# Start, hand-over to the scan, first expert pairs and last result of an adaLN block rearranged

### Which function is being tuned?

```python
def _layernorm(x, axis=-1, eps=1e-05):
    m = jnp.mean(x, axis=axis, keepdims=True)
    v = jnp.var(x, axis=axis, keepdims=True)
    return (x - m) / jnp.sqrt(v + eps)
...
    def _L0_attn_ref(...):      # x is 8 x 512 x 128, state 16 wide
        xn = (x - mu) / jnp.sqrt(var + LN_EPS) * ln_gamma + ln_beta
        delta = jax.nn.sigmoid(jnp.einsum('btd,ds->bts', xn, w_delta) + b_delta)
        B_t = jnp.einsum('btd,ds->bts', xn, w_in) + b_in
        gate = jax.nn.sigmoid(jnp.einsum('btd,de->bte', xn, w_gate) + b_gate)
        def step(h, inp):
            d_t, b_t = inp
            h_new = jnp.tanh(h * d_t @ A + b_t)
            return (h_new, h_new)
        ...                     # scan over the 512 positions
        y = jnp.swapaxes(jnp.einsum('tbs,se->tbe', hs, C), 0, 1) * gate
        return y + x
    def _L0_ffn_ref(...):       # 4096 tokens, 32 routed and 8 zero experts, top 6
        logits = x @ classifier_weight.T
        scores = jax.nn.softmax(logits, axis=-1)
        _, topk_idx = jax.lax.top_k(scores + e_score_correction_bias[None, :], K)
        ...
        out0 = x * zero_w
        def body(out, xs):
            Wgu, Wd, we = xs
            gate, up = jnp.split(x @ Wgu.T, 2, axis=-1)
            y = jax.nn.silu(gate) * up @ Wd.T
            return (out + we[:, None] * y, None)
        ...
    mod = (_silu(L0_c) @ L0_wmod).reshape(L0_c.shape[0], 6, 1, -1)
    sa, ca, ga, sb, cb, gb = (mod[:, 0], mod[:, 1], mod[:, 2], mod[:, 3], mod[:, 4], mod[:, 5])
    ga = (2 * (ga >= 0) - 1) * jnp.maximum(jnp.abs(ga), 0.25)
    gb = (2 * (gb >= 0) - 1) * jnp.maximum(jnp.abs(gb), 0.25)
    h = _layernorm(x, axis=-1) * (1 + ca) + sa
    x = x + ga * _L0_attn_ref(h, ...)
    h = _layernorm(x, axis=-1) * (1 + cb) + sb
    x = x + gb * _L0_ffn_ref(h, ...)
    return x
```

### What does the change do?

- The positions of a batch are laid out so that one partition holds four rows that lie next to each other in x and out, which makes pieces of 2 KB in place of 512 bytes; the steps of the scan are addressed by place(k) accordingly.
- A row product makes CA1 and SA of two batches at once, four products in all; ScalarE copies all of them. The 1 is added in the multiplication of VectorE. The two products and copies for GA have banks of their own, and ScalarE's copies stand late.
- b_gate is loaded second, and the eight bias operations stand ahead of the first moments.
- VectorE reads the drive out of PSUM before ScalarE's sigmoid reads the same bank, and the second sigmoid is waited for only from the scan's second step.
- There are three early pairs in place of two, the transposition of the first batch's weights is ahead of the fourth pair's up product, and in the first batch Exp is ahead of a high part.
- The last batch's scaling, transposes and addition are done in two halves, and its two stores are issued by SyncE and by ScalarE.

```diff
...
@@ -164,9 +165,9 @@
         v_t = raw_d[:, 1536:2048].rearrange("p (j d) -> p j d", j=NT)
         GROUP = 4
         LEAD = 2
-        EARLY = 2
+        EARLY = 3
         FIRST = 2 * GROUP
-        EARLY_B = (DOWN_B, PREP_B)
+        EARLY_B = (DOWN_B, PREP_B, DOWN_B)
         LAG = 3 + LEAD
         route_own = sb("route_own", [P, GROUP, 512])
         first_w = route_own[:, 0, :].rearrange("p (j e i) -> p j e i", j=NT, e=2)
...
@@ -303,8 +305,8 @@
         out_dma = sem("out_dma")
         HALF = P // 2
-        x_halves = x.rearrange("b (s j h) d -> b h s j d", j=NT, h=2)
-        out_halves = out.rearrange("b (s j h) d -> b h s j d", j=NT, h=2)
+        x_halves = x.rearrange("b (s h j) d -> b h s j d", j=NT, h=2)
+        out_halves = out.rearrange("b (s h j) d -> b h s j d", j=NT, h=2)
         gu_view = gate_up[0:E_R].rearrange("(pair e2) (gu i) h -> e2 gu i pair h", e2=2, gu=2)
         kept_w = nc.dram_tensor("kept_w", [2, E_R + 1, 512], F32, kind="Internal").ap()
         N_SETUP_CONST = 11
...
@@ -353,10 +354,9 @@
         LATE_BANK = (3, 4, 5, 6, 2)
         assert len(SIDE_WORK) - N_IN_SCAN == len(LATE_BANK)
-        def rows_to(k):
-
-            b0 = 4 * ROW_ORDER[k][2]
-            return rows[:, ROW_ORDER[k][0], b0:b0 + 4, :].rearrange("p b d -> p (b d)")
+        def pair_rows(k):
+
+            return rows[:, R_CA1:R_SA + 1, 2 * k:2 * k + 2, :]
         block = ctx.enter_context(nc.Block())
@@ -364,6 +364,7 @@
         @block.sync
         def _(sp):
             sp.dma_start(wmod_sb[:, :], wmod).then_inc(in_wmod, 16)
+            sp.dma_start(bg3[:, :], b_gate.unsqueeze(0).broadcast_to([3, P])).then_inc(in_bg, 16)
             for b in range(B):
                 sp.dma_start(x_all[0:HALF, b, :, :], x_halves[b, 0]).then_inc(in_x[b // 2], 16)
             sp.dma_start(gb_col[:, 0:1], ln_gamma.unsqueeze(1)).then_inc(in_affine, 16)
...
@@ -387,7 +387,7 @@
             def leave(c):
                 sp.wait_ge(out_ready, c + 1)
-                for h in range(2):
+                for h in range(2 if c < B - 1 else 1):
                     sp.dma_start(out_halves[c, h], out_sb[h * HALF:(h + 1) * HALF, :, :]).then_inc(out_dma, 16)
             def spread_weights(n, par):
@@ -454,8 +454,9 @@
             const(g.memset(ones3[:, :], 1.0))
             const(g.memset(h_in0[:, :], 0.0))
             assert made[0] == N_SETUP_CONST + 2
-            const(g.tensor_copy(early_own[:, :].rearrange("p (e n) -> p e n", e=2),
-                                ident[0:E_R + 1, 3:5].unsqueeze(2).broadcast_to([E_R + 1, 2, INNER])))
+            for k in range(1, EARLY):
+                const(g.tensor_copy(early_own[:, k - 1, :].rearrange("p (e n) -> p e n", e=2),
+                                    ident[0:E_R + 1, 1 + 2 * k:3 + 2 * k].unsqueeze(2).broadcast_to([E_R + 1, 2, INNER])))
             def rstd(norm, par, b, before, shape, powed, done, used):
                 pool.wait_ge(before, b + 1)
...
@@ -585,8 +589,14 @@
             def take_rows(k):
                 act.wait_ge(rows_mm, k + 1)
-                add = {"bias": ones_col[:, 0:1]} if ROW_ORDER[k][1] == CA1 else {}
-                a.activation(rows_to(k), bank[:, ROWS_B[k], :], ACT.Identity, **add).then_inc(rows_act, 1)
+                a.activation(pair_rows(k), bank[:, ROWS_B[k], :].rearrange("p (v b d) -> p v b d", v=2, b=2),
+                             ACT.Identity).then_inc(rows_act, 1)
+
+            def take_ga(half):
+
+                act.wait_ge(ga_mm, half + 1)
+                a.activation(rows[:, R_GA, 4 * half:4 * half + 4, :].rearrange("p b d -> p (b d)"), bank[:, GA_B[half], :],
+                             ACT.Identity).then_inc(ga_act, 1)
             def first(b, par):
@@ -609,14 +619,13 @@
                 a.activation(xn_all[:, b, :], bank[:, MISC[par], :], ACT.Identity,
                              bias=gb_col[:, 1:2], scale=gb_col[:, 0:1]).then_inc(xnt_done, 1)
+            take_rows(0)
+            take_rows(1)
             first(0, 0)
             first(1, 1)
-            act.wait_ge(w_pad_done, 1)
             take_rows(2)
+            first(2, 0)
             take_rows(3)
-            first(2, 0)
-            take_rows(4)
-            take_rows(5)
             second(0, 0)
             act.wait_ge(in_affine, 32)
             first(3, 1)
@@ -631,11 +640,14 @@
                 affine(i * 2 + 2, 0)
             second(B - 2, 0)
             affine(B - 3, 1)
+            take_ga(0)
             affine(B - 2, 0)
             affine(B - 1, 1)
+            take_ga(1)
             act.wait_ge(small_done, 1)
             for g in range(GROUPS):
                 act.wait_ge(proj_done, g + 1)
+                act.wait_ge(drive_out, g + 1)
                 a.activation(delta[:, g * T:(g + 1) * T], bank[:, PROJ_B[g], :], ACT.Sigmoid,
                              bias=small_rep[:, S + P:S + P + 1]).then_inc(delta_out, 1)
@@ -643,7 +655,7 @@
             for n in range(SWEEP_STEPS):
                 k = n % SEG_LEN
                 act.wait_ge(step_mm, n + 1)
-                a.activation(H4[:, :, k, :], by_group(bank[:, SCAN[n % 2], 0:COLS]), ACT.Tanh).then_inc(step_h, 1)
+                a.activation(H4[:, :, place(k), :], by_group(bank[:, SCAN[n % 2], 0:COLS]), ACT.Tanh).then_inc(step_h, 1)
                 if n > 0:
                     kind, m = SIDE_WORK[n - 1]
                     act.wait_ge(side_mm, n)
...
@@ -712,6 +724,8 @@
                         prepare_weights(0)
                     if not has_prev and p == 4:
                         prepare_h2(1, 1)
+                    if not has_prev and p == 5:
+                        prepare_exp(1)
                     if not has_next and p == PAIRS - 1:
                         high_part(q - 1, (p - 1) % 4)
                     elif not has_prev and p == 3:
@@ -725,7 +739,7 @@
                         prepare_z(1)
                     if has_next and has_prev and p == 1:
                         prepare_h2(c + 1, 1 - par)
-                    if has_next and p == 5:
+                    if has_next and has_prev and p == 5:
                         prepare_exp(c + 1)
                     if has_next and p == 11:
                         prepare_weights(c + 1)
@@ -742,6 +756,8 @@
             experts(B - 2, 0, True, True, False)
             experts(B - 1, 1, True, False, False)
             high_part(B * PAIRS - 1, (PAIRS - 1) % 4)
+            act.wait_ge(out_ready, B)
+            act.dma_start(out_halves[B - 1, 1], out_sb[HALF:P, :, :]).then_inc(out_dma, 16)
         @block.vector
@@ -775,8 +791,20 @@
                     last = v.bn_aggr(mv[:, norm, par, j, :], source[:, par, j, :])
                 last.then_inc(done, 1)
+            dve.wait_ge(in_bg, 16)
+            chain(v.tensor_copy(bg_part[:, 0, :], bg3[:, :]))
             dve.wait_ge(ct_mm, 1)
             v.tensor_copy(c_silu_t[:, :], bank[:, SETUP_B, 0:B]).then_inc(ct_done, 1)
+            dve.wait_ge(pool_const, N_SETUP_CONST)
+            chain(v.tensor_tensor(bg_rest[:, 0, :], bg3[:, :], bg_part[:, 0, :], ALU.subtract))
+            chain(v.tensor_copy(bg_part[:, 1, :], bg_rest[:, 0, :]))
+            chain(v.tensor_tensor(bg_rest[:, 1, :], bg_rest[:, 0, :], bg_part[:, 1, :], ALU.subtract))
+            v.tensor_copy(bg_part[:, 2, :], bg_rest[:, 1, :])
+            chain(v.tensor_scalar_mul(bg_mix[:, :], bg_part[:, 0, :], ident[0:3, 0:1]))
+            chain(v.scalar_tensor_tensor(out=bg_mix[:, :], in0=bg_part[:, 1, :], scalar=ident[0:3, 1:2], in1=bg_mix[:, :],
+                                         op0=ALU.mult, op1=ALU.add))
+            v.scalar_tensor_tensor(out=bg_rows[:, :], in0=bg_part[:, 2, :], scalar=ident[0:3, 2:3], in1=bg_mix[:, :],
+                                   op0=ALU.mult, op1=ALU.add).then_inc(bg_done, 1)
             dve.wait_ge(in_x[0], 16 * N_X)
             spread(lambda j: x_all[:, 0, j, :], stats1[:, 0], spread1)
             dve.wait_ge(spread1, 1)
@@ -785,13 +813,6 @@
             dve.wait_ge(spread1, 2)
             moments(0, 1, stats1, moments1)
-            def take_rows(k):
-
-                dve.wait_ge(rows_mm, k + 1)
-                v.tensor_scalar_add(rows_to(k), bank[:, ROWS_B[k], :], 1.0 if ROW_ORDER[k][1] == CA1 else 0.0).then_inc(rows_dve, 1)
-
-            take_rows(0)
-            take_rows(1)
             dve.wait_ge(mod_mm, 1)
             raw = bank[:, SETUP_B, GA * B:NMOD * B].rearrange("p (m b) -> p m b", b=B)
             chain(v.tensor_copy(modt[:, GA:NMOD, :], raw))
@@ -812,7 +833,8 @@
                 if has_last:
                     dve.wait_ge(spread2, b)
                 dve.wait_ge(z1_done, b + 1)
-                v.tensor_tensor(h_all[:, b, :, :], h_all[:, b, :, :], row(R_CA1, b), ALU.mult).then_inc(h_chain, 1)
+                v.scalar_tensor_tensor(out=h_all[:, b, :, :], in0=row(R_CA1, b), scalar=1.0, in1=h_all[:, b, :, :],
+                                       op0=ALU.add, op1=ALU.mult).then_inc(h_chain, 1)
                 if has_last:
```

(142 more changed lines are left out.)

### Where does the old version spend its time?

One profiled execution on the slowest core, in us unless ns is written; L12 is line 12 of the kernel. 1 busy time (PEld: TensorE's weight loads), 2 busy tenths in 40 slices (PEclk: granted clock), 3 DMA queues, 4 the chain that ended last, 5 costly groups with the idle time before them and its releaser, 6 DMA issues.

```text
span 391.8 us, 6193 instructions
## 1 busy us (share of the span) xinstructions
PE 369.4 (94%) x1773; PEld 287.4 (73%) x1773; DVE 283.7 (72%) x769; ACT 245.7 (63%) x464; POOL 248.1 (63%) x283
## 2 busy tenths in 40 slices
PE   8566799999989999999999999999999999999994
PEld 5432387866767878887887888788888887888882
DVE  3999467266689869866967696789569866967663
ACT  3798765446656875757575758557764757555451
POOL 4688866523459757856776576658557856666562
PEclk9959999999999999999999999999999999999999
DMA  8991000000496981694189229904981595189301
GB/s 197 173 190 34 1 0 2 2 0 7 144 205 143 201 178 28 157 212 95 35 201 215 42 61 221 208 8 103 220 165 27 135 219 111 34 196 213 75 1 27
DMA packets 33929, 43.93 MB, mean 112 GB/s; under 512 B 2845, under 2 KB 16352, under 8 KB 33896
## 3 DMA queue, kind: packets, MB, share of 16 engines
q1 hardware_dynamic: 31704, 42.50, 52.0%
q10 hardware_dynamic: 2192, 1.05, 1.3%
HBM read 40.90 MB, written 2.64 MB: 111 GB/s over the span
## 4 chain that ended last, share of the span: by engine, by line
PE 80%; DVE 6%; ACT 4%; issue 2%; DMA 1%; POOL 1%; POOLq 0%; SPq 0%; DVEq 0%; ACTq 0%
PE bank L1367 22%; PE bank L1369 21%; PE bank L1368 21%; PE bank L1285 2%; PE bank L1302 2%; PE bank L1259 2%; PE bank L1351 2%; PE bank L1279 1%; PE bank L1264 1%; ACT xn_all L603 1%; PE bank L1184 1%; PE bank L1387 1%; DMA x_all<-kept_w 1%; PE bank L1363 1%; DVE stats L768 1%
## 5 line engine op out<-in xcount | busy, mean ns | idle before, releaser
L549 POOL TENSOR_TENSOR act_lo<-gu_raw,act_hi 128x512 fp32r<-128x512 f32 x127 | 165.2, 1308 | 99.4 <-ACT act_hi L703 93.8
L1069 DVE TENSOR_TENSOR bank<-gu_raw,bank 128x512 f32<-128x512 f32 x126 | 87.0, 691 | 63.4 <-ACT gu_raw L710 36.5
L703 ACT ACTIVATE act_hi<-gu_raw 128x512 fp32r<-128x512 f32 x128 | 80.4, 628 | 56.9 <-DVE gu_raw L1090 53.1
L1367 PE MATMUL bank<-h_hi,w_hi 128*128 128x512 f32 x254 | 103.9, 409 | 2.1 <-ACT gu_raw L710 1.5
L710 ACT ACTIVATE gu_raw<-bank 128x512 f32<-128x512 f32 x128 | 75.4, 590 | 46.2 <-PE bank L1369 45.6
L1369 PE MATMUL bank<-h_hi,w_lo 128*128 128x512 f32 x254 | 100.6, 396 | 0.0
L1368 PE MATMUL bank<-h_lo,w_hi 128*128 128x512 f32 x254 | 100.5, 396 | 0.0
L1367 PEld LDWEIGHTS bank<-h_hi,w_hi 128*128 128x128 f32 x254 | 47.8, 188 | 14.5 <-ACT gu_raw L710 2.1
L1369 PEld LDWEIGHTS bank<-h_hi,w_lo 128*128 128x128 f32 x254 | 47.8, 188 | 11.5
L1368 PEld LDWEIGHTS bank<-h_lo,w_hi 128*128 128x128 f32 x254 | 47.8, 188 | 9.7
L1367 PE MATMUL bank<-act_hi,w_hi 128*128 128x512 f32 x128 | 51.1, 399 | 0.1
(11 more groups left out here) (178 smaller groups left out, 505.0 us busy)
## 6 DMA issues: line engine op xcount, KB each, us to landing
scan_in<-kept_w SPq DMA_DIRECT2D x16, 512.0 KB, 13.0
route_own<-kept_w SPq DMA_DIRECT2D x16, 512.0 KB, 13.6
x_all<-kept_w SPq DMA_DIRECT2D x14, 512.0 KB, 6.0
rows_room<-kept_w SPq DMA_DIRECT2D x14, 512.0 KB, 9.6
gu_raw<-_L_ffn_gate_up_proj_dram SPq DMA_DIRECT2D x4, 512.0 KB, 9.6
rows_room<-kept_w SPq DMA_DIRECT2D x8, 256.0 KB, 7.2
out_dram<-dn_raw SPq DMA_DIRECT2D x16, 128.0 KB, 2.5
x_all<-in_L_attn_x_dram SPq DMA_DIRECT2D x8, 128.0 KB, 4.8
```

Of the source, the lines that this page charges most:

```text
L549: g.tensor_tensor(act_lo[:, p % 4, :], act4[:, p % 4, :], act_hi[:, p % 4, :].bitcast(F32), ALU.subtract).then_inc(lo_done, 1)
L703: a.activation(act_hi[:, slot, :], act4[:, slot, :], ACT.Identity).then_inc(hi_done, 1)
L1069: v.tensor_tensor(bank[:, UP_B[p % 4], :], silu_g[:, q % 3, :], bank[:, UP_B[p % 4], :], ALU.mult).then_inc(gated_done, 1)
L1367: mm(dst, w_hi[:, which, pair, :], hi, start=first, stop=False)
```

### How long did it take before?

| what | before |
|---|---|
| time, median of 3 runs (lowest to highest) | 394.3 us (393.46 to 394.83) |
| time of the profiled execution | 393.84 us |
| its span | 391.8 us |
| TensorE busy | 369.4 us (94%) |
| VectorE busy | 283.7 us (72%) |
| ScalarE busy | 245.7 us (63%) |
| GpSimd busy | 248.1 us (63%) |
| granted TensorE clock, mean | 0.986 |
| eight small VectorE operations of the gate bias (L832 to L848) | 2.0 us, summed |
| VectorE waits for the first x | 1.9 us, until 7.1 us |

### What happened to the run time?

Run time went down by 1.2%.

| what | before | after |
|---|---|---|
| time, median of 4 runs (lowest to highest) | 394.47 us (393.46 to 394.83) | 389.56 us (389.49 to 389.58) |
| ratio to before, 95% interval | | 0.9879 (0.9861 to 0.9898) |
| span of the profiled execution | 391.8 us | 387.7 us |

The account below looks back on a forecast made before the run. TensorE bounds the unchanged expert loop, so only stages around it give time; VectorE and ScalarE together bound the normalisations. Terms 1.8 + 0.5 + 1.1 + 0.9 = 4.3 us, from 394.3 to 390.0 us, range 387.9 to 392.4.

Parts of the forecast that it names:

- the expert stage: First batch of the experts: spreading pair 2 by TensorE removes its wait for weights through DRAM, for one more product: 1.1 us.
- the normalisations: Normalisations, 20 to 35 us, bound by VectorE and ScalarE together: less work on both gives 1.8 of a possible 3.2 us.
- the end: After the last product: scaling, transposes and addition overlap in halves, about 0.6 us; two parallel output issues, perhaps 0.3 us.
- the hand-over to the scan: Between projection and scan: the sigmoid, read after the drive, overlaps the first step's product and tanh: 0.5 us.
- the start: Loading of x: longer rows may bring the first batch some tenths sooner, but bias work fills that gap; counted as nothing.
- The feared way to slower: At the start: bias rows requested behind wmod delay conditioning and first normalisation about 2 us; near 396 us, slower given 0.05.

### Why the time came out where it did

The main cause of the measured 1.2% is the first batch of the experts: 2.41 of the 4.1 us by which the profiled span fell lie between its first product and the transposition for batch 2. And in it the larger part is the order of instructions on ScalarE. The change moves one Exp, of the next batch's routing, ahead of a high part that waits for VectorE, so that its table load falls into this wait: with Exp alone put back behind the high part, that stretch took 39.69 in place of 38.32 us and the kernel 391.02 in place of 389.56 us.

The total of 390.0 us was forecast well, but in part by luck: the expert stage gave 1.3 us more than its term, the normalisations 1.1 us, the end 0.5 us and the hand-over to the scan 0.2 us less, the start gave 0.3 us that was counted at nothing, and these misses nearly cancel.

- **The expert stage was forecast at 1.1 us, for the third early pair, and gave 2.41 us.** The forecast took TensorE's 1.5 us idle between 105 and 110 us for a result of pair 2's wait for its weights from DRAM. That wait is indeed in the chain that leads to the idle time: VectorE waited 2.1 us until 102.4 us for the read, and behind it ScalarE came late to a high part, two table loads of 1.28 us and the Silu that TensorE waited for. With the third pair as the only change to the expert stage, the stretch was 0.98 us shorter than before, so this price was about right. The step that failed was to count nothing for the new place of Exp, which stands in the same chain: as the only change to the stage it made the stretch 1.54 us shorter. Taken out of the changed kernel one by one, the third pair cost 0.48 us and the place of Exp 1.37 us.
- **The normalisations were forecast at 1.8 us, for 3.2 us less work on VectorE, and gave 0.68 us.** That both engines bound the stage was right; that half of VectorE's relief would come through was the term mis-sized. The eight bias operations gave 0.62 us, since the time rose by that in this stretch with them alone put back, and the stretch was then within 0.06 us of before although VectorE still had no row copies. Where the copies had been, VectorE waited 1.01 us for ScalarE at the first multiplication. After that ScalarE is the limit, busy without a gap for 15.1 us. The diff also has TensorE do nine products with zeros (keep_warm) in place of four behind one batch of this stage; no run takes that back.
- **Pieces of 2 KB for x were counted at nothing, and with pieces of 512 bytes put back alone the kernel took 390.42 in place of 389.56 us.** The first moments then began at 7.65 instead of 6.80 us, and the last stretch was 0.18 us longer. The 0.85 us are more than the 0.31 us by which the start improved over before, and the traces show two things that stand against the full gain. First, b_gate's load now stands ahead of x in SyncE's queue, and the first issue of x moved from 1.25 to 1.62 us; this load was not taken out alone. Second, in the changed kernel VectorE does not wait for x any more: the bias operations last until 6.87 us and the first moments follow without a gap, so x that comes earlier gives nothing further. The figure is not sharp either: with the same loads but without these operations ahead of x, VectorE waited for x until 7.10 us, so in that run x came at least 0.3 us later than in the changed kernel's trace.
- **The drive read ahead of the sigmoid was forecast at 0.5 us and gave 0.33 us.** The two readings of the bank follow each other as before; only the scan's first product and tanh moved under them. No run takes this back alone; the 0.33 us are the difference of the two traces, and they are there in full at the end of the product of the scan's second step.
- **The end was forecast at 0.9 us and gave 0.40 us.** Halving gave 0.35 us where 0.6 was meant, for a half is not half the price: the scaling took 0.75 us whole, and its first half released TensorE after 0.49 us. Two issues in parallel, together with the pieces of 2 KB, gave 0.05 us from the issue to the end where 0.3 was meant for the issues alone, though the issuing itself fell from 1.19 to 0.54 us; in five other kernels with this end it was up to 0.4 us. With the two issues but pieces of 512 bytes this part took about 3.6 us, no less than the 3.46 before, so no gain is shown for the issues by themselves.
- **The feared way to slower did not come about.** b_gate was there before VectorE had its conditioning product; that copy began at 4.76 us, against 5.01 before.

### What carries over to other kernels?

When an engine idles, follow the chain behind its wait all the way back and ask of each link whether the change touches it. Here a DRAM read that ended at 102.3 us and two 1.28 us table loads from 105.7 us on were links of the chain to the same 1.5 us of idle time, and shortening at either place helped, by 0.98 and by 1.54 us; the forecast had priced one of them. A table switch does best where its engine would wait anyway: moving one Exp ahead of the instruction that waits cost no work and was the largest single gain. Where two engines are both near 5.0 us of each 5, count for relief on one of them only what the trace leaves until the other takes over the chain.

### What did the runs show that I had not expected?

- Pieces of 2 KB against 512 bytes: 128 KB of x landed in 4.1 to 4.7 against 5.3 us on SyncE's queue and in 5.0 to 5.4 against 6.0 us on ScalarE's, six kernels against one with the same loads in the same order; before, with pieces of 512 bytes but without b_gate's load ahead of x, it was 4.8 and 5.7 us. The Trainium skill (page "DMA: Bandwidth & Descriptors", Specifications) puts the smallest transfer for line rate at 512 bytes; here the step from 512 bytes to 2 KB still gave this.
- A table load here costs 1.28 us and nothing further: after Silu or a high part it starts at once, and the next function follows 1.30 us after its start. The Trainium skill (page "ScalarE: Activation LUTs", What ACT_TABLE_LOAD costs) counts a drain of about 1.38 us besides; in these traces none stands next to either load, and the measurement decides.
- What an edit gives depends on which others stand beside it. The third pair gave 0.98 us when it came first and 0.48 us when it came last, Exp's place 1.54 and 1.37 us. VectorE's wait for the DRAM read shows why for the pair: it was 2.1 us before, 1.4 us with Exp's new place alone and 1.1 us with the earlier transposition besides, so less was left for the third pair to take away.
